# Windowed attention in an audio tower: exponentials that read the score banks, scores made in two pairs

## The diff under test

VectorE writes the biased scores back into the PSUM bank they came from, and not into the SBUF tile of the exponentials; ScalarE reads the bank and writes that tile. So it is now ScalarE that waits until the tile has been transposed, and a bank is free for new scores when its exponentials are done (a_e_r), where it was free when the scores had been biased (a_mx_r). The scores of groups 0 and 1 are made at the head of turn 0, those of groups 2 and 3 at the head of turn 1. The unread product is gone.

```diff
-        def scores(i, l):
+        def scores(i, l, pair):
             pe.wait_ge(a_q_r, i * 2 + (l + 1))
             pe.wait_ge(a_kz_r, i * 2 + (l + 1))
             if l or exists(i, -1):
-                pe.wait_ge(a_mx_r, i * 8 + 4 * l)
-            for u in range(4):
+                pe.wait_ge(a_e_r, i * 8 + (4 * l + 2 * pair - 2))
+            for u in (2 * pair, 2 * pair + 1):
                 r = slice(32 * u, 32 * u + 32)
                 nc.tensor.matmul(scores_bank(u), a_q[l][r, :], a_kz[l][r, :], start=True, stop=True).then_inc(a_sc_r, 1)
-
-        def unread(i, l):
-            pe.wait_ge(a_mx_r, i * 8 + (4 * l + 1))
-            nc.tensor.matmul(scores_bank(0), eye, c("a_bias", 0, 512), start=True, stop=True)
...
-            if u == 0 and exists(i, 0):
-                scores(i, l)
-            if u == 3 and exists(i, 0):
-                unread(i, l)
+            if u < 2 and exists(i, 0):
+                scores(i, l, u)
...
             if exists(ib, 0):
                 act.wait_ge(a_mx_r, ib * 8 + (tb + 1))
+                if tb >= 4 or exists(ib, -1):
+                    act.wait_ge(a_pt_r, ib * 8 + (tb - 3))
                 for k in range(4):
-                    P = a_P[tb % 4][:, 128 * k:128 * (k + 1)]
-                    m = nc.scalar.activation(P, P, ACT.Exp, bias=a_mx[tb % 4][:, k:k + 1], scale=-1.0, accum_out=a_sm[tb % 4][:, k:k + 1])
+                    m = nc.scalar.activation(a_P[tb % 4][:, 128 * k:128 * (k + 1)], scores_bank(tb)[:, 128 * k:128 * (k + 1)], ACT.Exp, bias=a_mx[tb % 4][:, k:k + 1], scale=-1.0, accum_out=a_sm[tb % 4][:, k:k + 1])
...
                 v.wait_ge(a_sc_r, i * 8 + (t + 1))
-                if t >= 4 or exists(i, -1):
-                    v.wait_ge(a_pt_r, i * 8 + (t - 3))
                 nc.vector.memset(spare[:, 24 + t:25 + t], 0.0)
                 for k in range(4):
-                    m = nc.vector.tensor_tensor_reduce(a_P[t % 4][:, 128 * k:128 * (k + 1)], scores_bank(t)[:, 128 * k:128 * (k + 1)],
+                    m = nc.vector.tensor_tensor_reduce(scores_bank(t)[:, 128 * k:128 * (k + 1)], scores_bank(t)[:, 128 * k:128 * (k + 1)],
```

More of the change, by code:

```diff
@@ L1766, in setup7_pe @@
         if k == 1:
-            pe.wait_ge(a_mx_r, NP * 4)
+            pe.wait_ge(a_e_r, NP * 4)
         elif k == 0:
```

## The computation

```python
qkv = xw @ qkv_weight.T + qkv_bias          # 64 windows x 128 positions x (3 x 64)
q, k, v = ...                               # 8 heads of 8
attn = einsum('whqd,whkd->whqk', q * hd ** -0.5, k)
attn = attn + rpb                           # bias by head and distance, 8 x 128 x 128
attn = softmax(attn, axis=-1)
out = einsum('whqk,whkd->wqhd', attn, v)
out = out @ proj_weight.T + proj_bias
h = h + out
```

## The kernel as it stood

| | |
|---|---|
| median of three runs | 1196.39 us (1194.78 to 1198.95) |
| span of the profiled execution | 1197.4 us |
| TensorE busy | 1135.9 us (95%) |
| VectorE busy | 867.5 us (72%) |
| ScalarE busy | 746.6 us (62%) |
| GpSimd busy | 623.6 us (52%) |
| exponentials (line 789), 512 | 213.2 us, and 172.7 us for reading the sums |
| biased scores (line 842), 512 | 117.9 us |
| unread product (line 691) and scores (line 686) | the same 512 columns, 58 records of one and 232 of the other from 190 to 500 us |

### Profiler output for the unedited kernel

How to read it: one execution, slowest core, us unless ns; L and a number is a source line. 1 busy time by engine, 2 the same in 40 slices (tenths; PEclk the granted TensorE clock), 3 DMA queues, 4 the chain that set the end, 5 groups by cost and what they waited for, 6 DMA issues and landing times.

```text
span 1197.4 us, 43096 instructions
## 1 busy us (share of the span) xinstructions
PE 1135.9 (95%) x16198; PEld 785.2 (66%) x16198; DVE 867.5 (72%) x3148; ACT 746.6 (62%) x2429; POOL 623.6 (52%) x939
## 2 busy tenths in 40 slices
PE   6988989999999989999999998999999999999997
PEld 3346855555555568878888886777777764567665
DVE  5984678999999888888888885555555555765664
ACT  0126869999999845555556555555555556655453
POOL 6012458888888734565655655333333332355545
PEclk9998989999999999999999999999999999899999
DMA  7000000000000000000000000000000000000000
GB/s 243 1 1 1 2 2 2 0 0 0 0 0 0 1 2 3 0 0 0 0 0 0 0 1 2 2 2 2 2 2 2 2 2 1 1 11 19 9 18 19
DMA packets 10863, 10.66 MB, mean 9 GB/s; under 512 B 9232, under 2 KB 9872, under 8 KB 10640
## 3 DMA queue, kind: packets, MB, share of 16 engines
q1 hardware_dynamic: 10768, 9.35, 2.6%
HBM read 7.25 MB, written 2.10 MB: 8 GB/s over the span
## 4 chain that ended last, share of the span: by engine, by line
PE 68%; ACT 20%; DVE 5%; issue 4%; POOL 2%; DMA 0%; SPq 0%; ACTq 0%; POOLq 0%; DVEq 0%
ACT big L789 14%; PE bank L1534 9%; PE bank L1891 5%; PE bank L1909 5%; PE bank L1529 5%; PE bank L1168 5%; PE bank L1517 3%; PE bank L159 3%; PE bank L1157 3%; PE bank L1249 3%; PE bank L1181 3%; PE bank L1198 2%; PE bank L1659 2%; PE bank L1219 2%; PE bank L1239 2%
## 5 line engine op out<-in xcount | busy, mean ns | idle before, releaser
L789 ACT ACTIVATE big<-big 128x128 f32<-128x128 f32 x512 | 213.2, 569 | 2.7 <-DVE big L842 2.7
L789 ACT ACTIVATION_READ_ACCUMULATOR big<-big 128x1 f32 x512 | 172.7, 368 | 0.0
L620 POOL TENSOR_TENSOR big<-big 128x512 f32<-128x512 f32 x128 | 132.8, 1040 | 46.0 <-DVE big L831 44.8
L1627 POOL TENSOR_TENSOR big<-g_a,g_b 64x64 f32<-64x64 f32 x128 | 45.4, 355 | 159.1 <-DVE g_a L1617 159.1
L1071 POOL TENSOR_TENSOR big<-big 128x512 f32<-128x512 f32 x64 | 66.7, 1042 | 115.2 <-DVE big L1366 115.2
L842 DVE CUSTOM_DVE_ANT_0 big<-bank,cst 128x128 f32<-128x128 f32 x512 | 117.9, 286 | 2.9 <-issue 2.8
L1608 DVE TENSOR_TENSOR_SCAN g_t<-g_zero_r,bank 128x128 f32<-128x128 f32 x128 | 53.8, 420 | 83.2 <-ACT g_zero_r L1581 83.2
L738 PEld LDWEIGHTS bank<-cst,big 128*128 128x128 f32 x512 | 56.9, 143 | 63.2 <-POOL big L620 24.0
L1581 ACT ACTIVATE g_zero_r<-bank,g_bias 128x64 f32<-128x64 f32 x128 | 40.8, 319 | 88.4 <-PE bank L1534 88.4
L1952 ACT ACTIVATE big<-bank 128x512 f32<-128x512 f32 x128 | 66.0, 603 | 45.3 <-PE bank L1891 45.3
L1821 POOL TENSOR_TENSOR big<-big 128x512 f32<-128x512 f32 x48 | 60.9, 1270 | 63.5 <-DVE big L2028 61.0
(11 more groups left out here) (272 smaller groups left out, 3142.4 us busy)
## 6 DMA issues: line engine op xcount, KB each, us to landing
cst<-consts_dram SPq DMA_DIRECT2D x1, 3364.5 KB, 14.4
out_dram<-h SPq DMA_DIRECT2D x8, 256.0 KB, 2.6
big<-x_dram SPq DMA_DIRECT2D x3, 512.0 KB, 5.8
cst<-consts_dram SPq DMA_DIRECT2D x3, 256.0 KB
big<-x_dram SPq DMA_DIRECT2D x1, 513.0 KB, 4.2
big<-consts_dram SPq DMA_DIRECT2D x4, 96.0 KB, 2.2
cst<-consts_dram SPq DMA_DIRECT2D x4, 48.0 KB, 2.0
g_ih_exchanged<-consts_dram SPq DMA_DIRECT2D x2, 96.0 KB, 7.4
```

The costliest lines, as they stand in the source:

```text
L620: nc.gpsimd.tensor_tensor(P, P, a_rs[t % 4].unsqueeze(2).to_broadcast([128, 4, 128]), ALU.mult).then_inc(a_n_r, 1)
L789: m = nc.scalar.activation(P, P, ACT.Exp, bias=a_mx[tb % 4][:, k:k + 1], scale=-1.0, accum_out=a_sm[tb % 4][:, k:k + 1])
```

## Timing with the edit

Run time went up by 4.6%.

The kernel after takes 1247.95 us (median of 4 runs, 1246.67 to 1264.99) against 1197.29 us for the kernel before (median of 4 runs). The medians stand 50.7 us or 4.2% apart; the ratio over all the runs, among them the one of 1264.99 us, is 1.0461, 95% interval 1.0427 to 1.0495. The prediction was 1242 us with a range of 1222 to 1262; time and direction are inside it, but the loop it was summed over is not the one that the runs show.

What follows compares the result with a forecast made beforehand. The prediction had ScalarE setting the pace before, then a closed loop in which it waits: about 9.0 us a pass against 7.5, 1.5 us in 31 passes being 46 us, so 1242 us, range 1222 to 1262.

Steps and rivals of the forecast that it cites:

- the loop it was summed over: One pass, from the end of group 2's exponentials through both score pairs, biasing and exponentials to the next: about 9.0 us.
- a pair costs as much as all four: TensorE's scores: two pairs should take about 1.12 us each, where four side by side took 1.14 us together.
- the removed product gives nothing back: TensorE: the unread product saves 1.12 us, but nothing was removed where the second pair stands, ahead of transposes and q, k, v.
- the late release of the banks starts the loop: First score pair waits for group 2's exponentials of the pass before, ending at 398.36, so TensorE starts about 0.75 us later.
- loss of 1.5 us a pass: Each pass of four head groups goes from 7.5 to about 9.0 us; over 31 passes, 46 us.
- 9.4 less 0.1 and 0.2: Pass length: 9.4 us summed, less 0.1 for ScalarE reading a bank and 0.2 or so for gaps TensorE spends waiting.
- ScalarE would wait: ScalarE, busy all 80 us of the stretch before, waits in a closed loop of about 9.0 against 7.5 us.
- Faster exponentials: Opposite case: if ScalarE stays the limit, 512 exponentials reading a bank gain about 15 us: 1182 us; chance of faster 0.10.
- 0.03 us from the durations: ScalarE's gain for each exponential reading a bank, from an activation taking 0.66 us against 0.69.

## Afterwards

### Why the prediction was right about the time, and what it had wrong

**The main cause, shown.** The kernel went from 1197 to 1248 us because the scores, once one group of four products side by side in 1.14 us, became two pairs of 1.13 us each, and the second pair went into TensorE's work ahead of transposes and of the q, k, v products, on the loop that paces the stage. With the scores in two pairs and no unread product, but with the biased scores still in SBUF and the banks released as before, the kernel took 1248.13 us, the same as with the whole change. A pass takes 8.75 us at full clock where it took 7.69: 33 us of the 51. The other 18 or so are TensorE's clock: with the unread product put back into the changed kernel the granted clock was 1.00 from 220 to 380 us, where it had been 0.87 to 0.89, the pass length was the same 8.75, and the time 1228.63 us.

**That a pair costs as much as all four: right.** The forecast held 1.12 us for each pair, from one product of full height taking as long as four side by side; each pair took 1.13 us. The Trainium skill, in "TensorEngine Tiling (Array Packing)", Theoretical Speedup, gives a speedup of up to four times for a dimension of 32 or less and up to two for one of 64 or less. This case has no single score product beside them, so the factor itself is not shown; its rows show that four side by side took 1.14 us and two side by side 1.13, so that two pairs need 2.26 us for the same work.

**That the removed product gives nothing back: half right.** The forecast said nothing was removed from the path where the second pair was added. Leaving the product out of the old kernel gave 1198.44 us against 1196.07, and TensorE then waited for GpSimd 22 times between 230 and 400 us, 22.8 us in all. But the forecast had no term for the clock. After the change the granted clock moved between its two levels, 2.4 and 1.2 GHz, as in these windows of the changed kernel (us, PE busy, clock, DMA share, GB/s):

```profile
200.00:210.00 10.00, 8.97 (x103) 0.90 0.00 0
210.00:220.00 10.00, 9.79 (x61) 0.59 0.00 0
...
230.00:240.00 10.00, 9.79 (x67) 0.57 0.00 0
...
280.00:290.00 10.00, 8.97 (x91) 1.00 0.00 0
```

A mean of 0.57 to 0.59 means more than 8 of those 10 us at the lower level, with 61 to 67 records instead of 91 to 103; a busy share of 9.79 there is slow matmuls, not more work. The fall does not come in every pass, since full-clock stretches of the same loop go on for 60 us. The Trainium skill, in "TensorE: Matmul & The Clock Gate", Part 1, says that "the default state is throttled, and activity releases the throttle"; the traces agree in that added work, read by nobody, brought the clock to 1.00 and saved 19 us. But less work was not by itself enough for the fall: the old kernel without the product had TensorE busy for only 68.2 of 80 us, with waits of about 1 us for GpSimd in every pass, and kept 1.00 from 220 to 380 us, while the changed kernel had it busy for 52.6 of 60 us even in a stretch at full clock. What sets off the fall in one kernel and not in the other stays open.

**That the late release of the banks starts the loop: wrong.** The forecast let the first pair wait for the exponentials of group 2 of the pass before, and closed a loop through the biasing of group 2 and its four exponentials, about 9.0 us long. The wait counts 4l - 2 finished groups, which ends with group 1 of the pass before. The trace of the changed kernel shows that it did not bind: the last sum of group 1 was read at 403.28, and the pair started at 407.24, when the last read of group 2 had only just begun:

```profile
403.28 0.24 ACT L784 ACTIVATION_READ_ACCUMULATOR big<-bank,big 128x1 f32 x1
...
407.23 0.21 ACT L784 ACTIVATION_READ_ACCUMULATOR big<-bank,big 128x1 f32 x1
407.24 1.13 PE L686 MATMUL bank<-big 32*128 32x512 f32 x4 [0.16 <-issue]
```

The pairs with the old release took the same time, 1248.13 us, so the release is not what costs the time. The loop that paces the stage goes from the keys to the reciprocal, GpSimd's 1.04 us, the transposes, the scores, the q, k, v products and back to the keys; neither the biasing of group 2 nor an exponential is in it. Moving the second pair behind the q, k, v products, so that it runs beside this chain, gave 1215.3 us. The forecast's loss of 1.5 us a pass, from 7.5 to 9.0, was close by luck: the pass at full clock went from 7.69 to 8.75 us, 1.06 us for the pair, and the low clock, which it did not have, made up the rest, 18 us of the 51. Its own terms, 9.4 less 0.1 and 0.2, come to 9.1 and not 9.0.

**That ScalarE would wait: right.** From 300 to 380 us it was busy 80 of 80 us before, and 61.1 after. Faster exponentials could not help where ScalarE waits in every pass. An added 1.13 us lengthened the pass by 1.06, so by estimate the loop from the keys back to the keys had less than 0.1 us to spare before: there were two limits side by side, and the profile showed only the one with no idle time.

### What to carry to other kernels

A stage in which one engine is busy all the time can have a second loop just as long through in-order queues; before adding work at a place in one engine's order, follow what is released behind that place until it comes back, and see whether the work that goes away lay on the loop or inside a wait. Work moved from inside a wait to ahead of a release can cost nearly its full length (1.06 us a pass for 1.13 here), and what helps is a place behind what others wait for (the new order alone gave 33 us back, 14 of them with the clock). A product that nobody reads can be what keeps TensorE's clock up, but that needs the comparison in the kernel at hand: leaving it out cost 2 us before the change and 19 us after it.

### What the hardware showed that was not expected

The same instruction has ScalarE rows of different lengths in two kernels. The exponential that reads SBUF took 642 ns in the median from 300 to 340 us before, where ScalarE never idled, and 388 ns in the kernel with the scores in pairs and the storage as before, where ScalarE was busy 73 of 80 us, with the same operands. The third line is the exponential that reads the bank, in the kernel after:

```profile
L789 ACT ACTIVATE big<-big x84: 608/642/679, 300.2 to 339.8; 128x128 f32<-128x128 f32 x84
```

```profile
L787 ACT ACTIVATE big<-big x75: 384/388/402, 300.4 to 339.8; 128x128 f32<-128x128 f32 x75
```

```profile
L784 ACT ACTIVATE big<-bank,big x72: 358/372/412, 301.8 to 339.4; 128x128 f32<-128x128 f32 x72
```

(minimum, median and maximum in ns.) Why the rows differ is not shown. What one costs is the distance of starts: four exponentials and their sums took 403.96 to 405.50 before, 0.39 us each, and those that read the bank start at 405.94, 406.30, 406.64 and 406.98, 0.34 to 0.36 apart. The forecast had taken 0.03 us from the durations; the distances give about 0.04, by estimate 20 us in 512 exponentials, and none of it is seen in the time. The Trainium skill, in "ScalarE: Activation LUTs", What ACT_TABLE_LOAD costs, gives 280 ns + 0.833 ns an element with a bias operand, by estimate 387 ns for 128: the 388 ns of the kernel where ScalarE had time to spare agree, the 642 ns of the kernel where it had none do not.

VectorE pays for writing a bank: its biasing rows start 0.25 us apart (405.02, 405.26, 405.51) where they started 0.21 apart (400.47, 400.68, 400.89), and with the scores in two pairs that too is absent from the time: 1248.13 us without it and 1247.95 with it.
